# Mask flags turned on TensorE instead of sent by DMA, keys' products behind the first query head, first chunk reordered, second query projection ahead of the fourth output tile

### What does this kernel compute?

```python
def block(x, ctx, mask, g1, g2, rms_scale, q_w, kv_w, out_w, router_w, lora_down, lora_up):
    xn = rmsnorm(layernorm(x), rms_scale)            # x: 4 x 1024 x 512
    mn = rmsnorm(ctx, rms_scale)                     # ctx: 4 x 1024 x 512
    q = rope(einsum('BTD,NDH->BTNH', xn, q_w), 1024 + pos) * 128 ** -0.5   # 4 heads of 128
    k, v = rope(mn @ kv_w[0], pos), mn @ kv_w[1]     # one key/value head
    probs = softmax(where(mask, q @ k.T, -2.38e38))
    x = x + tanh(g1) * einsum('BTNH,NHD->BTD', probs @ v, out_w)
    y = layernorm(x)
    gates = softmax(top2(y[:, 0] @ router_w.T))      # 8 experts
    down = einsum('blh,erh->bler', y, lora_down)     # rank 16
    return x + tanh(g2) * (y + einsum('bler,ehr,be->blh', down, lora_up, gates))
```

### What does the change do?

The row of mask flags is made by a transpose on TensorE into PSUM, and the DMA from the 16 partitions is gone. SyncE reads one group number at first instead of four, and issues the context's dims ahead of its tokens, and x's tokens ahead of the down and up weights. ScalarE makes the high parts of all of x before those of the query weights. TensorE forms the keys and values after the first query head and before the second. GpSimd scales the context statistics before the first head's rotation, and the rotation of the keys on VectorE no longer waits for the high part of the values. In the first chunk the work on the second sequence's context is done later, on all engines. The load of the output weights comes after that of the second context. In the later chunks TensorE does the second query projection of the next chunk before the fourth output tile, which goes to bank ob and not to qb. The router's steps come later within a chunk.

```diff
--- before.py
+++ after.py
...
+        seen_row = tp[0][0:1, 0:B * NG].rearrange("o (b g) -> o b g", g=NG)
...
         def out_bank(c, t):
             if c == N - 1 and t >= 2:
                 return lg[:, (t - 2) * 512:(t - 1) * 512]
-            return (ob, qb)[t % 2][:, :]
+            return (ob, qb, ob, ob)[t][:, :]
 
...
             def load_ctx(b, group, first):
                 tokens, dims = ctx_raw(first)
+                load(dims.rearrange("p (o k) n -> p o k n", o=1),
+                     ctx_dim[b, :, bass.ds(group, 1), :, :], "ctx_d_in")
                 load(tokens.rearrange("p (o t) d -> p o t d", o=1),
                      ctx_tok[b, :, bass.ds(group, 1), :, :], "ctx_t_in")
-                load(dims.rearrange("p (o k) n -> p o k n", o=1),
-                     ctx_dim[b, :, bass.ds(group, 1), :, :], "ctx_d_in")
                 load(ktab.rearrange("p (o t) f n -> p o t f n", o=1), k_table[:, bass.ds(group, 1), :, :, :], "ktab_in")
...
             def short():
-                groups = [sp.value_load(flags[0:1, b:b + 1], min_val=0, max_val=NG - 1) for b in range(B)]
-                load_ctx(0, groups[0], True)
-                load_mask(0, groups[0])
+                def group_of_batch(b):
+                    return sp.value_load(flags[0:1, b:b + 1], min_val=0, max_val=NG - 1)
+
+                group = group_of_batch(0)
+                load_ctx(0, group, True)
+                load_mask(0, group)
                 load(qtab[:, 0], q_table[:, 0], "tab_in0")
+                load_tokens(0)
                 load_late(0)
-                load_tokens(0)
                 load(raw_q[:, 1], q_w[:, 1], "q_in1")
                 load(router32[:, :, :], router_w, "rt_in")
                 load(qtab[:, 1], q_table[:, 1], "tab_in1")
@@ -271,15 +274,17 @@
                 sp.wait_ge(s["c_done"], 2)
                 sp.wait_ge(s["ctx_stats"], 2)
                 load_tokens(1)
-                load_late(1)
                 for c in range(N):
                     if keys_next(c):
                         b = c // 2 + 1
+                        group = group_of_batch(b)
                         sp.wait_ge(s["x_done"], 4 * c + 6)
                         sp.wait_ge(s["k_sum"], b)
                         sp.wait_ge(s["bias_ok"], b)
-                        load_ctx(b, groups[b], False)
-                        load_mask(b, groups[b])
+                        load_ctx(b, group, False)
+                        load_mask(b, group)
+                        if c == 0:
+                            load_late(1)
                         sp.wait_ge(s["c_done"], 2 * b + 2)
                         sp.wait_ge(s["ctx_stats"], 2 * b + 2)
                         load_dims(c + 2)
...
                 ctx_low(0, True)
+                ctx_scale(0)
                 query(0)
-                ctx_scale(0)
                 ln1_scale(0, 0)
                 ln1_scale(0, 1)
                 query(1)
-                x_low(1, 1, (0, 1, 2))
                 normalize(0)
-                x_low(1, 1, (3,))
+                x_low(1, 1, (0, 1))
                 normalize(1)
                 query(2)
-                ctx_low(1, False)
-                ctx_scale(1)
+                x_low(1, 1, (2, 3))
                 query(3)
+                ln1_scale(1, 0)
+                ln1_scale(1, 1)
                 normalize(2)
                 query(4)
                 normalize(3)
+                ctx_low(1, False)
+                ctx_scale(1)
                 query(5)
-                ln1_scale(1, 0)
-                ln1_scale(1, 1)
                 query(6)
                 normalize(4)
                 query(7)
...
             def v_high(u, dst):
-                act.wait_ge(s["ctx_step"], 4 * (u + 1))
-                act.wait_ge(s["kv_full"], 2 * u + 2)
+                act.wait_ge(s["k_step"], 6 * (u + 1))
                 for kt in range(KT):
...
-            act.wait_ge(s["seen_ok"], 1)
-            act.dma_start(seen_row.rearrange("o b g -> o (b g)"), seen[:, :]).then_inc(s["seen_in"], 16)
-            x_high(0, 0, (0, 1))
+            x_high(0, 0, range(KC))
             wq_high(0)
-            x_high(0, 0, (2, 3))
...
                 ctx_high(0, True)
                 wkv_high()
                 swap_halves(0)
-                swap_halves(1)
                 q_high(0)
                 v_high(0, v[0][0])
-                x_high(1, 1, (0, 1))
                 k_high(0, kT[0][0][:, :])
-                x_high(1, 1, (2, 3))
-                q_high(1)
+                swap_halves(1)
                 gates()
                 exps(0)
+                q_high(1)
                 wq_high(1)
-                down_up_high()
+                x_high(1, 1, (0, 1))
                 exps(1)
                 tp_high(0)
+                x_high(1, 1, (2, 3))
                 swap_halves(2)
                 e_high(0, "pv_full", 1)
                 tp_high(1)
                 q_high(2)
                 swap_halves(3)
-                ctx_high(1, False)
                 exps(2)
...
-            centre_wq(0)
             for k in (1, 3):
                 dve.wait_ge(s["x_hi"], k + 1)
                 low(xT[0][1][:, k, :], xraw[:, k, :], xT[0][0][:, k, :], "x_odd_done")
+            centre_wq(0)
             wq_low(0)
...
                 wkv_low()
                 ctx_stats(0, True)
-                ln1(0, 0)
                 q_cos(0)
                 mask_bias(0)
+                ln1(0, 0)
+                keys_rope(0)
+                q_low(0)
+                v_low(0, v[0][1], v[0][0])
+                k_low(0, kT[0][1][:, :], kT[0][0][:, :])
                 ln1(0, 1)
                 q_cos(1)
-                q_low(0)
                 centre_down()
-                keys_rope(0)
-                v_low(0, v[0][1], v[0][0])
-                k_low(0, kT[0][1][:, :], kT[0][0][:, :])
-                q_low(1)
                 minima(0)
                 centre_wq(1)
+                q_low(1)
                 inverses(0)
                 wq_low(1)
                 minima(1)
-                down_up_low()
                 inverses(1)
                 tp_low(0)
                 q_cos(2)
                 e_low(0)
+                tp_low(1)
                 ln1(1, 0)
-                tp_low(1)
                 q_low(2)
                 q_cos(3)
                 minima(2)
                 e_low(1)
-                ctx_stats(1, False)
-                mask_bias(1)
+                ln1(1, 1)
                 inverses(2)
+                q_low(3)
+                down_up_low()
                 q_cos(4)
-                q_low(3)
                 minima(3)
                 tp_low(2)
                 inverses(3)
                 q_low(4)
                 q_cos(5)
                 e_low(2)
-                ln1(1, 1)
+                ctx_stats(1, False)
                 tp_low(3)
+                mask_bias(1)
+                minima(4)
                 q_low(5)
+                q_cos(6)
+                inverses(4)
+                keys_rope(1)
+                e_low(3)
+                v_low(1, v[1][1], v[1][0])
+                k_low(1, kT[1][1][:, :], kT[1][0][:, :])
                 out_low()
-                keys_rope(1)
-                v_low(1, v[1][1], v[1][0])
-                q_cos(6)
-                k_low(1, kT[1][1][:, :], kT[1][0][:, :])
-                minima(4)
-                e_low(3)
                 q_low(6)
-                inverses(4)
                 q_cos(7)
...
-                    if not odd:
-                        residual(c - 1, 2)
-                        ln2(c - 1, 2)
-                    else:
-                        y_low(c // 2)
+                    residual(c - 1, 2)
 
                     tp_low(i + 2)
-                    if odd:
-                        router_max(c // 2)
+                    ln2(c - 1, 2)
                     if not last:
                         q_low(n)
                     minima(i + 3)
                     if odd:
+                        y_low(c // 2)
+                    inverses(i + 3)
+                    if not last:
+                        q_cos(n + 1)
+                    if odd:
+                        router_max(c // 2)
+                        e_low(i + 2)
                         router_gate(c // 2)
-                        residual(c - 1, 2)
-                    inverses(i + 3)
+                    if not last:
+                        ln1(c + 1, 0)
                     residual(c - 1, 3)
-                    if odd:
-                        d_low(c - 1)
-                        ln2(c - 1, 2)
-                    ln2(c - 1, 3)
-                    e_low(i + 2)
+                    if not odd:
+                        e_low(i + 2)
                     if keys_next(c):
                         keys_rope(u)
                         v_low(u, v[u % 2][1], v[u % 2][0])
-                    if not last:
-                        q_cos(n + 1)
-                        ln1(c + 1, 0)
```

(129 more changed lines are left out.)

### What did one profiled run look like?

How to read it: one execution, slowest core, us unless ns; L and a number is a source line. 1 busy time by engine, 2 the same in 40 slices (tenths; PEclk the granted TensorE clock), 3 DMA queues, 4 the chain that set the end, 5 groups by cost and what they waited for, 6 DMA issues and landing times.

```text
span 476.0 us, 6673 instructions
## 1 busy us (share of the span) xinstructions
PE 418.0 (88%) x2112; PEld 348.2 (73%) x2112; DVE 307.0 (65%) x806; ACT 238.4 (50%) x569; POOL 247.9 (52%) x391
## 2 busy tenths in 40 slices
PE   3557929799989999899989998999899989979893
PEld 2445729698778887787878886887788868868682
DVE  2578735856667586946786668657685668464543
ACT  2527626444726555664555447555565556344212
POOL 2367575364556755755576466566467546232111
PEclk9796978999799999999999999999999999987898
DMA  6580520222002232132013320321022002000202
GB/s 177 194 362 1 202 88 1 88 90 88 2 0 90 90 117 86 45 133 89 1 44 134 114 90 0 128 74 66 2 89 90 0 0 90 1 2 0 88 1 95
DMA packets 11483, 36.32 MB, mean 76 GB/s; under 512 B 2352, under 2 KB 2352, under 8 KB 11184
## 3 DMA queue, kind: packets, MB, share of 16 engines
q1 hardware_dynamic: 11408, 35.81, 21.2%
q10 hardware_dynamic: 32, 0.00, 0.0%
HBM read 27.42 MB, written 8.39 MB: 75 GB/s over the span
## 4 chain that ended last, share of the span: by engine, by line
PE 62%; DVE 13%; POOL 7%; ACT 7%; issue 4%; DMA 4%; SPq 1%; POOLq 0%; ACTq 0%; DVEq 0%
PE qb L1296 12%; PE ob L1255 12%; PE db L1255 11%; PE lg L1255 8%; PE qb L1255 7%; PE enc L1390 6%; PE tp L1265 4%; ACT probs L654 3%; DVE pT_l L817 3%; POOL probs L453 2%; DMA x<-in_x_tok_dram 2%; ACT q_swap L543 2%; DMA seen_row<-seen 1%; DVE st L935 1%; DVE q_rot L917 1%
## 5 line engine op out<-in xcount | busy, mean ns | idle before, releaser
L453 POOL TENSOR_SCALAR probs<-probs,lrec 128x256 f32<-128x256 f32 x128 | 60.8, 493 | 70.2 <-DVE lrec L1037 70.2
L654 ACT ACTIVATE probs<-probs,lmin 128x256 f32<-128x256 f32 x128 | 63.6, 498 | 46.5 <-DVE lmin L1031 46.3
L1296 PE MATMUL qb<-xT_h,wq_h 128*128 128x512 f32 x120 | 49.9, 416 | 15.3 <-DVE q_rot L917 7.0
L543 ACT ACTIVATE pT_h<-tp 128x512 fp32r<-128x512 f32 x64 | 34.8, 594 | 54.5 <-PE tp L1265 54.3
L1031 DVE CUSTOM_DVE_ANT_0 probs<-lg,bias,rs 128x256 f32<-128x256 f32 x128 | 54.4, 478 | 3.7 <-PE lg L1255 3.6
L817 DVE TENSOR_TENSOR pT_l<-tp,pT_h 128x512 fp32r<-128x512 f32 x64 | 40.9, 680 | 23.1 <-ACT pT_h L543 23.0
L400 POOL TENSOR_TENSOR q_swap<-q_swap,qtab 128x512 f32<-128x512 f32 x32 | 41.6, 1300 | 26.6 <-ACT q_swap L543 24.9
L543 ACT ACTIVATE q_swap<-qb 64x512 f32<-64x512 f32 x60 | 35.5, 592 | 33.1 <-PE qb L1296 32.1
L351 POOL TENSOR_TENSOR xT_l<-xraw,xT_h 128x512 fp32r<-128x512 f32 x30 | 41.2, 1394 | 17.9 <-ACT xT_h L543 17.9
L1255 PE MATMUL lg<-kT_h,qT_h 128*128 128x256 f32 x128 | 40.7, 318 | 10.9 <-DVE qT_l L817 9.4
L1296 PE MATMUL qb<-xT_h,wq_l 128*128 128x512 f32 x120 | 48.2, 402 | 0.0
(11 more groups left out here) (210 smaller groups left out, 1119.2 us busy)
## 6 DMA issues: line engine op xcount, KB each, us to landing
xraw<-in_x_dim_dram SPq DMA_DIRECT2D x16, 512.0 KB, 4.7
x<-in_x_tok_dram SPq DMA_DIRECT2D x16, 512.0 KB, 4.8
out_dram<-x SPq DMA_DIRECT2D x14, 512.0 KB, 2.6
xraw<-in_ctx_tok_dram SPq DMA_DIRECT2D x3, 512.0 KB, 3.8
xraw<-in_ctx_dim_dram SPq DMA_DIRECT2D x3, 512.0 KB, 4.6
probs<-in_q_w_dram SPq DMA_DIRECT2D x2, 512.0 KB, 6.8
ktab<-in_k_table_dram SPq DMA_DIRECT2D x4, 256.0 KB, 4.9
qtab<-in_q_table_dram SPq DMA_DIRECT2D x2, 512.0 KB, 8.3
```

The costliest lines, as they stand in the source:

```text
L453: pool.tensor_scalar(p, p, lrec[:, i % 2, qt:qt + 1], 1.0, ALU.mult, ALU.mult)\
L543: act.activation(dst, src, ACT.Copy, scale=scale).then_inc(s[done], 1)
L654: act.activation(p, p, ACT.Exp, bias=lmin[:, i % 2, qt:qt + 1], scale=-1.0, accum_out=lsum[:, i % 2, qt:qt + 1]).then_inc(s["ex_done"], 1)
L1296: last = pe.matmul(q_bank(n)[:, :], wq[p][:, k, h * HD:(h + 1) * HD], xT[home][q][:, k, :], start=(k == 0 and j == 0), stop=(k == KC - 1 a ...
```

### How long did it take before?

| what | value |
|---|---|
| median of 3 runs | 479.16 us (478.37 to 479.16) |
| profiled execution | 477.69 us, span 476.0 us |
| TensorE matmul busy | 418.0 us, 88% of the span |
| VectorE, ScalarE, GpSimd busy | 65%, 50%, 52% |
| TensorE in 0 to 20 us | 6.94 us busy, granted clock 0.86 |
| TensorE in 20 to 46 us | 17.41 us busy, granted clock 0.83 |
| TensorE in 46 to 80 us | 24.58 us busy, granted clock 0.81 |
| TensorE in 133 to 185 us | 50.76 us busy, granted clock 1.00 |
| TensorE in 400 to 476 us | 63.38 us busy |

### Faster or slower?

Change in run time: +2.2%.

The changed kernel is slower. Its median is 488.46 us (486.77 to 489.04), beside 478.76 us (478.29 to 479.16) for the kernel before on the same chip. The ratio is 1.0217, with a 95% interval of 1.0184 to 1.0250.

The account below looks back on a forecast made before the run. TensorE was taken to bound the kernel from about 80 us on, starving before that. The sum was 479.2 - 9 (start) - 4 (first chunk) - 4 (later chunks) + 1 (router) = 463 us, range 456 to 470 us.

Parts of the forecast that it names:

- Flags on TensorE and earlier loads: Start: a transpose replaces the 6.62 us flags DMA, context loads go out 7 to 8 us earlier; 9 us saved.
- The first chunk's long wait: First chunk: of TensorE's 8.5 us wait for the fourth head's low part, 4 us saved, the rest paid again.
- Carrying this lead to the end: Start and first chunk to the kernel's end: 9 us and 4 us taken off 479.2 us in full.
- The router's waits: Later chunks: 3.4 us of waits for the router's first row become similar waits for low parts; 0 or 1 us lost.
- The second projection ahead of the fourth output tile: Later chunks: most of six waits for the rotated head, 7.0 us in sum, goes; 4 us saved.
- The way to the slower side: Earlier loads delay first and output weights; router's wait costs about 3 us in four chunks; about 481 us; slower 0.03.

### Why was the prediction wrong?

The main cause of the measured outcome is this: the start became 11 us faster and lost all of it in one wait for a load that had not moved, and the later chunks became about 12 us slower because the router's chain in every second chunk was started too late. Each loss went away when its part alone was put right: with the output weights split earlier the kernel took 479.06 us, with the router's steps and the third output tile put back 476.6 us, and with both losses away 467.03 us. The prediction was 463 us and the change took 488.46 us, for 478.76 us before.

1. **Flags on TensorE and earlier loads: right.** I expected the context's loads to be issued 7 to 8 us earlier, the first query projection about 2 us, the keys' turn about 10 us and the first logits 9 us. The loads went out at 6.77 us for 14.29, the projection started at 15.67 us for 16.81, the keys' turn came at 27.65 us for 35.90 and the first logits at 29.41 us for 37.57, 8.2 us earlier.
2. **The first chunk's long wait: the sum nearly right, the wait itself not.** I counted 4 us of the 8.5 us wait for the fourth head's low part as saved, which made 13 us of lead with the start. This wait fell to 0.7 us, but a wait of 4.6 us before the second head and a longer one before the third (2.0 for 0.9 us) came in. TensorE was through with the eighth projection at 84.16 us, where it was 95.30 us: 11.1 us of lead, so 2.9 us for the 4.
3. **Carrying this lead to the end: the step that failed first.** The sum took the lead as a saving of the whole. It did not price the wait that TensorE meets next. The transposed output weights share a buffer with the plain ones, and their DMA goes out only when the plain ones are split. The split now stood behind the second context's keys on ScalarE and VectorE, and the DMA went out at 87.98 us (88.10 us before). TensorE waited 8.79 us, and the product behind the wait ran at a lower clock, 5.46 us for 3.73. That is 10.5 us of the 11.1. With the split moved into idle time of ScalarE and VectorE alone, the DMA went out at 77.29 us, the wait was 0.93 us, and the kernel took 479.06 us, 9.4 us less by the medians (about 8 us by the ratios). With the changed start and the old later chunks but the old place of the split, it took 477.2 us, ratio 0.9978 (0.9935 to 1.0022): no gain from the faster start.
4. **The router's waits: the term that was most mis-sized.** I had 3.4 us of waits for the router's first row turn into waits of the same size, at most 1 us lost; the part behind the first residual became 11.9 us longer. In the changed kernel that wait is gone, but TensorE waits 6.7 us for the router's input row and 11.4 us for the gated down product. Row, scores, ranks, gate and down product form one chain through four engines, and the whole chain was moved behind the fourth head's logits: the gate came 9.8 us later in the second chunk, 6.9 us of which reached the down product. Putting only the router's steps (with the third output tile beside them and the down product) back in the odd chunks took the kernel to 476.6 us, 12 us less. Moving only the last link, the splitting of the down product, gave 485.45 us, 3 us less by the medians and no gain that the intervals show, because the gate was late already.
5. **The second projection ahead of the fourth output tile: no gain shown, 4 us forecast.** The waits for the rotated head did fall, from 7.0 to 2.3 us. With the router's steps back in place the time from the first residual to the end was 363.3 us, and with the old order of all later chunks it was 363.2 us. Waits for the rotated keys (5.5 us) and for the final sum (6.6 us) came in place of those removed. I counted a wait that went as time saved. In place of 15.2 us of such waits with the old order stood 14.8 us with the new one; that VectorE had the same work to do in the same chunk is my reading of this, and no run tests it.
6. **The way to the slower side was named, one half of it by another mechanism.** The sentence on the opposite outcome had the earlier loads delaying the first weights and the output weights, whose product then holds up the second chunk, and the router's wait falling on TensorE in four chunks at about 3 us each, 481 us in all. The product did hold up the second chunk, but not because of a late load: the first projection came earlier, not later, and the plain output weights had landed some 19 us before ScalarE split them. What held them was the order of instructions. The router's waits came in four chunks, 4.5 us each on average. I gave slower a chance of 0.03, which was far too little for two mechanisms that I had named.

The two losses together account for the outcome. With both taken away (the changed start, the split early, the old later chunks) the kernel took 467.03 us, ratio 0.9765 (0.9702 to 0.9828). That is 0.045 below the changed kernel's ratio of 1.0217. The split early alone brings 0.017 of it and the old later chunks alone 0.024, together 0.041; the difference lies within the intervals.

The lower clock is a part of the loss. TensorE's busy time rose from 418.0 to 424.0 us for the same matmuls but the small one of the flags, so about 6 us of the 11.3 us between the spans shows as slower matmuls. For the later chunks the kernel with the router's steps put back is the nearest comparison: behind the first residual it was idle for 24.7 us and busy for 338.6 us, and the changed kernel for 32.7 and 344.2 us. So 8 us of this loss is waiting and 5.6 us is slower matmuls. The two can be had apart: with only the splitting of the down product moved, TensorE was idle for nearly as long as in the changed kernel (32.1 us), in shorter waits, and busy for 339.6 us. Its gain in the profile is thus one of clock. These are single executions, and the busy time of three kernels with the same later chunks differs by up to 3 us.

### What carries over to other kernels?

When a stage is made faster, follow TensorE to the first thing that it has not waited for so far, and ask what that hangs on: a load that waits for a buffer does not move because its reader comes earlier. A chain that passes several engines has to be started early as a whole, and moving its last link gives little. Count a wait that a reordering removes as saved only if the engine that it waited for has less to do, or later deadlines elsewhere.

### What did the runs show of the hardware?

Short waits can cost clock as well, but the same wait does not always do so. In the changed kernel TensorE waited for the gated down product for 2.52, 2.52 and 2.50 us in three chunks and then did the same matmuls. These are the 4 us from the end of each wait: stretch, length, then busy time and instructions of TensorE, its weight loads, VectorE, ScalarE and GpSimd, granted clock, DMA share, GB/s.

```profile
142.66:146.66 4.00, 4.00 (x18) 3.73 (x19) 3.96 (x10) 0.81 (x2) 2.69 (x7) 0.69 0.00 0
248.15:252.15 4.00, 3.65 (x20) 3.10 (x21) 3.96 (x10) 0.81 (x2) 2.69 (x7) 1.00 0.00 0
354.66:358.66 4.00, 4.00 (x17) 3.62 (x18) 3.97 (x10) 0.81 (x2) 2.69 (x7) 0.65 0.02 4
```

The clock fell behind the first and the third and stayed up behind the second. Behind the shorter waits of the kernel with the splitting of the down product moved, 1.3 and 1.6 us in each of these chunks, it was 1.00 every time, and so it was behind all six waits of 1.0 to 1.2 us for a rotated head in the kernel before.

Nor does every dip have a long wait ahead of it, and the work alone does not explain it either. These rows are the kernel before, right behind the router's twelve products with 8 columns each, in the second and in the fourth chunk:

```profile
124.00:128.00 4.00, 4.00 (x17) 3.81 (x18) 3.49 (x14) 2.21 (x7) 2.23 (x6) 0.50 0.00 0
...
228.49:232.49 4.00, 4.00 (x24) 3.54 (x24) 3.61 (x18) 2.38 (x9) 2.35 (x6) 1.00 0.00 0
```

TensorE counts as busy for the whole 4 us in both. In the first the clock is at its lower level of 1.2 GHz throughout and 17 matmuls are recorded, in the second it is at the upper level, 2.4 GHz, with 24. So a dip seen once in one trace is not yet a cost of the instruction beside it: look at the same place in the next chunks.
